# Eight-core attention and feed-forward kernel: order of own-x loads, of the first gelu, of the z tiles before the turning of x1, and of four casts

**Profile.** How to read it: one execution, slowest core, us unless ns; L and a number is a source line. 1 busy time by engine, 2 the same in 40 slices (tenths; PEclk the granted TensorE clock), 3 DMA queues, 4 the chain that set the end, 5 groups by cost and what they waited for, 6 DMA issues and landing times.

```text
span 1750.3 us, 26434 instructions; the slowest of 8 cores (1731.8 to 1750.3 us)
## 1 busy us (share of the span) xinstructions
PE 1586.7 (91%) x8672; PEld 780.5 (45%) x8672; DVE 685.4 (39%) x1394; ACT 620.3 (35%) x1253; POOL 96.2 (5%) x137
## 2 busy tenths in 40 slices
PE   6888999999999999959999959999995999999585
PEld 2444454454445444524444524444542444464232
DVE  2435265355343534414345315334410634541053
ACT  3533624622461246300546201446300344630023
POOL 0111011001000100001000001000000000000000
PEclk9999999999999999989999979999997999999798
DMA  9899979636934592145940344941227244123401
GB/s 291 257 240 170 114 191 139 172 107 153 189 113 147 131 196 70 60 141 185 148 177 25 119 168 135 198 152 61 76 94 257 93 161 151 49 76 118 168 1 48
DMA packets 72046, 242.47 MB, mean 139 GB/s; under 512 B 4960, under 2 KB 10224, under 8 KB 61296
## 3 DMA queue, kind: packets, MB, share of 16 engines
q1 hardware_dynamic: 60320, 190.86, 32.5%
q0 software_dynamic: 11600, 49.93, 19.0%
HBM read 252.40 MB, written 52.43 MB: 174 GB/s over the span
## 4 chain that ended last, share of the span: by engine, by line
PE 84%; DMA 7%; ACT 3%; issue 2%; SPq 1%; DVE 1%; DVEq 1%; POOL 0%; ACTq 0%; POOLq 0%
PE ps L649 26%; PE ps L617 24%; PE ps L702 6%; PE ps L773 6%; PE ps L694 6%; PE ps L601 6%; PE ps L633 3%; DMA x_ring<-xnb 2%; PE ps L804 2%; PE ps L731 2%; DMA x_ring<-xtb 2%; PE ps L591 1%; DMA wf<-xo 1%; SPq L462 1%; ACT p_sb L925 1%
## 5 line engine op out<-in xcount | busy, mean ns | idle before, releaser
L649 PE MATMUL ps<-p_sb,x_ring 128*128 128x512 bf16 (+2 forms) x2304 | 477.5, 366 | 83.7 <-DMA x_ring<-xnb 81.1
L617 PE MATMUL ps<-x_ring,zt 128*128 128x512 bf16 (+3 forms) x2208 | 447.1, 363 | 5.1 <-ACT zt L816 2.7
L649 PEld LDWEIGHTS ps<-p_sb,x_ring 128*128 128x128 bf16 x2304 | 219.9, 99 | 317.5 <-issue 96.9
L953 DVE TENSOR_REDUCE nm<-ps 128x1 f32<-128x512 f32 (+3 forms) x288 | 185.7, 647 | 335.8 <-PE ps L617 335.8
L617 PEld LDWEIGHTS ps<-x_ring,zt 128*128 128x128 bf16 x2208 | 210.6, 98 | 233.4 <-issue 7.0
L826 ACT ACTIVATE p_sb<-ps,nm 128x512 bf16<-128x512 f32 (+3 forms) x288 | 187.5, 651 | 243.0 <-DVE nm L953 242.7
L842 ACT ACTIVATE zt<-ps,b_sb 128x512 bf16<-128x512 f32 x256 | 169.8, 690 | 36.9 <-PE ps L694 34.9
L1083 DVE CAST ot<-ps 128x512 bf16<-128x512 f32 x32 | 22.1, 692 | 358.1 <-PE ps L649 358.1
L702 PE MATMUL ps<-zt,wf 128*128 128x512 bf16 x512 | 148.9, 383 | 13.8 <-ACT zt L842 13.8
L816 ACT ACTIVATE ot<-ps 128x512 bf16<-128x512 f32 x32 | 19.1, 597 | 378.1 <-PE ps L649 378.1
L694 PE MATMUL ps<-p_sb,wf 128*128 128x512 bf16 x512 | 149.1, 383 | 0.6 <-ACT p_sb L816 0.6
(11 more groups left out here) (75 smaller groups left out, 957.6 us busy)
## 6 DMA issues: line engine op xcount, KB each, us to landing
x_ring<-xtb SPq DMA_DIRECT2D x67, 1024.0 KB, 6.8
x_ring<-xnb SPq DMA_DIRECT2D x48, 1024.0 KB, 6.6
xnb<-xn POOLq DMA_DIRECT2D x8, 2048.0 KB, 41.9
out<-x POOLq DMA_DIRECT2D x28, 512.0 KB, 3.9
xtb<-xt POOLq DMA_DIRECT2D x12, 1024.0 KB, 22.3
x_ring<-xnb SPq DMA_DIRECT2D x16, 768.0 KB, 7.8
x<-xo SPq DMA_DIRECT2D x20, 512.0 KB, 7.5
p_sb<-xo SPq DMA_DIRECT2D x12, 512.0 KB, 28.7
```

What stands on the lines that cost most here:

```text
L617: mm = t.matmul(ps[b][:, 0:w], zt[:, ec * 512 + j * 128:ec * 512 + (j + 1) * 128], xs[:, off + ec * 512:off + ec * 512 + w], start=(ec == ...
L649: mm = t.matmul(ps[b][:, q0:512], ring[:, off + k * step:off + k * step + 128], P[:, p0 + q0:p0 + 512], start=(c == 0 and k == 0), stop=(c ...
L953: v.tensor_reduce(nm[:, k:k + 1], src[:, 0:width(g, c, j)], AX.X, ALU.max, negate=True).then_inc(s_nm, 1)
```

**Timings so far.**

| | before |
|---|---|
| median of the runs | 1752.79 us |
| the profiled execution | 1751.83 us, span of its slowest core 1750.3 us |
| spans of the cores | 1731.8 to 1750.3 us |
| TensorE busy | 1586.7 us, 91% |
| VectorE, ScalarE busy | 685.4 us (39%), 620.3 us (35%) |
| granted TensorE clock, mean of the core | 0.964 |
| L633 (turning tiles) idle, waiting for ScalarE's evictions of Wv Wo | 4.5 us |
| an output store (L405), issue to landing | 3.9 us, median |
| an own-x load of 512 KB into x (L494), issue to landing | 7.5 us, median |
| a value load of 1 MB (L443), issue to landing | 6.6 us, median |

**Task.**

```python
q, k, v = x @ Wq, x @ Wk, x @ Wv
scores = where(causal_mask, -inf, q @ k.T)
x = layernorm(x + softmax(scores * 1024 ** -0.5) @ v @ Wo)
P = x @ U1                     # 1024 -> 256
H = gelu(P @ V1 + b1)          # 256 -> 4096
Q = H @ U2                     # 4096 -> 256
x = layernorm(x + Q @ V2 + b2)
```

**Change tried.** SyncE issues the own x of groups 4 to 7 behind the loads of all value stripes, no longer between the stripes 5 and 6. From group 3 on, VectorE does all pieces of the second norm behind the stripes e = 1 and 3. ScalarE does the first gelu ahead of the last exponential of a group. The normed x1 is turned behind five z tiles, no longer six, and two z tiles stand behind the turning. In the first group, four casts of group 1's x (Y[0] to Y[3]) stand behind the evictions of Wv Wo and the turned tiles instead of between them.

```diff
--- before.py
+++ after.py
@@ -112,13 +112,14 @@
         if g == 0:
             turned_x(1, 1)
         if g + 1 < NG:
-            for f in range(6):
+            for f in range(5):
                 z(g + 1, f)
         for j in range(4):
             for h in range(2):
                 put(ring, ring_out, ("xt", g, j, h), "xt")
         if g + 1 < NG:
-            z(g + 1, 6)
+            for f in range(5, 7):
+                z(g + 1, f)
         for rc in range(2):
             put(ring, ring_out, ("p1", g, rc), "p1")
         if g + 1 < NG:
@@ -518,11 +519,11 @@
                     for e in range(2):
                         load_values(g, e, u)
                 for e in range(2, 8):
-                    if e == 6 and g >= 4:
-                        s.wait_ge(d_out, 64 * g)
-                        load_xo(g, x1)
                     for u in range(nu):
                         load_values(g, e, u)
+                if g >= 4:
+                    s.wait_ge(d_out, 64 * g)
+                    load_xo(g, x1)
             for j in range(4):
                 s.wait_ge(s_ln2, 4 * (NG - 1) + j + 1)
                 s.dma_start(out=out_d.ap()[4 * (NG - 1) + j],
@@ -793,7 +794,8 @@
                                              x16[:, c0:c0 + 128], idb[:, :])
                         mm.then_inc(s_full, 1)
                 if more:
-                    z_tile(g + 1, 6)
+                    for f in range(5, 7):
+                        z_tile(g + 1, f)
                 if g == 0:
                     t.wait_ge(d_u1, 16 * 8)
                 for j in range(4):
@@ -832,10 +834,10 @@
                         sc.activation(fac[:, j * 16:j * 16 + ti + 1], nm[:, j * 16:j * 16 + ti + 1],
                                       AF.Exp, bias=nmf[:, j:j + 1], scale=-1.0).then_inc(s_fac, 1)
 
-            def gelus(g):
+            def gelus(g, fcs=range(32)):
                 if g == 0:
                     sc.wait_ge(d_v1, 16 * 3)
-                for fc in range(32):
+                for fc in fcs:
                     b = tile_full(sc, ("h", g, fc))
                     if fc >= 8:
                         sc.wait_ge(s_u2, 31 * g + fc - 7)
@@ -887,16 +889,15 @@
                 for jj in range(2):
                     exps(0, ti, (2 * jj, 2 * jj + 1))
                     cast(BY_ACT[14 + 2 * ti + jj])
-            product_out("w", wvo, 1.0, 0, (0, 2))
-            cast(Y[1])
-            product_out("w", wvo, 1.0, 0, (4,))
-            cast(Y[3])
-            product_out("w", wvo, 1.0, 0, (6,))
+            product_out("w", wvo, 1.0, 0, (0, 2, 4, 6))
             for g in range(NG):
                 if g > 0:
-                    for ti in range(2 * g + 2):
+                    for ti in range(2 * g + 1):
                         exps(g, ti)
-                    gelus(g - 1)
+                    exps(g, 2 * g + 1, range(3))
+                    gelus(g - 1, range(1))
+                    exps(g, 2 * g + 1, range(3, 4))
+                    gelus(g - 1, range(1, 32))
                 for c, j in turn_order(g):
                     if j % 2 == 1:
                         n = width(g, c, j) // 128
@@ -905,6 +906,9 @@
                         sc.activation(blocks(c, j, n),
                                       b[:, 0:n * 128].rearrange("p (n k) -> p n k", k=128),
                                       AF.Copy).then_inc(out_of["turn_act"], 1)
+                if g == 0:
+                    cast(Y[1])
+                    cast(Y[3])
                 for e in range(0, 8, 2):
                     copy_out(("av", g, e), ot[:, e * 512:(e + 1) * 512], "ot_act")
                 if g == 0:
@@ -926,7 +930,8 @@
                                       b[:, 0:512].rearrange("p (n k) -> p n k", k=128),
                                       AF.Copy).then_inc(out_of["xt"], 1)
                 if more:
-                    z_out(g + 1, 6)
+                    for f in range(5, 7):
+                        z_out(g + 1, f)
                 for rc in range(2):
                     copy_out(("p1", g, rc), p1_sb[:, rc * 512:(rc + 1) * 512], "p1")
                 if more:
@@ -1057,11 +1062,7 @@
                 for c, j in order:
                     rescale(g, c, j)
                 if g == 0:
-                    product_out("w", wvo, 1.0, 0, (1, 3))
-                    cast(Y[0])
-                    product_out("w", wvo, 1.0, 0, (5,))
-                    cast(Y[2])
-                    product_out("w", wvo, 1.0, 0, (7,))
+                    product_out("w", wvo, 1.0, 0, (1, 3, 5, 7))
                 else:
                     ffn_middle(g - 1)
                 for c, j in order[:8]:
@@ -1069,6 +1070,9 @@
                         turn_out(g, c, j)
                 if g > 0:
                     ffn_out(g - 1)
+                else:
+                    cast(Y[0])
+                    cast(Y[2])
                 for c, j in order[8:]:
                     if j % 2 == 0:
                         turn_out(g, c, j)
@@ -1082,7 +1086,9 @@
                     src = tile_full(v, ("av", g, e))
                     v.tensor_copy(ot[:, e * 512:(e + 1) * 512], src[:, :]).then_inc(out_of["ot_dve"], 1)
                     if g > 0:
-                        for k in {1: (0, 1, 2), 3: (3, 4, 5), 5: (6, 7), 7: ()}[e]:
+                        early = {1: (0, 1, 2), 3: (3, 4, 5), 5: (6, 7), 7: ()}
+                        late = {1: (0, 1, 2, 3), 3: (4, 5, 6, 7), 5: (), 7: ()}
+                        for k in (early if g < 3 else late)[e]:
                             ln2_piece(g - 1, k)
                 if g == 0:
                     product_out("w", wvo, 1.0, 1, (1, 3))
```

**After the run.** Change in run time: -3.3%.

The changed kernel took 1692.38 us (median of four runs: 1683.9, 1685.7, 1699.0 and 1706.0 us) against 1752.67 us before. The ratio is 0.967 with a 95% interval of 0.957 to 0.976: faster, by about 60 us, where 97 us were forecast. The profiled execution is the one of 1705.98 us; its slowest core spans 1704.4 us, the others 1670.0 to 1692.8 us.

The account below looks back on a forecast made before the run. The prediction took TensorE, busy for 91% of the span, as the bound, its idle time being nearly all that could be won. It summed 81 + 12 + 4 + 2 - 2 = 97 us, so 1752.8 - 97 = 1656 us, range 1642 to 1680.

Parts of the forecast that it names:

- The argument on slack: Groups 4 to 7: own x, last in the queue, could land late, leaving near 1737 us; some 20 us slack against it.
- the 2 us set aside for group 0: Turning of x1 behind five z tiles, not six: group 0 may lose 2 us, subtracted in the sum.
- 4.5 us less about 2 us: First group: the casts' 4.5 us at the turning tiles go; perhaps 2 us come back at the evictions behind them.
- A lower granted clock: Whole kernel: a busier TensorE could be granted a lower clock, giving back a few us; not in the sum.

**Why the prediction was too low by 36 us.**

The direction was right. The forecast was 1656 us, in a range of 1642 to 1680 us, and 1692.4 us was measured.

**Own x behind the value loads: right, and slightly under-sized.** The forecast counted on the 81.1 us for which TensorE waited for values in groups 4 to 7. With this part alone (and the second norm done earlier, which was not tested apart) the kernel took 1665.4 us against 1753.2 us, 88 us less. On core 6 the stripes of groups 4 to 7 shrank by 86.1 us, though the wait there was 76.7 us in the profile: the first matmuls behind each long wait had also run at a lower clock (in the kernel before, core 6, the granted clock was 0.78 in the 8 us behind the wait of group 6, from 1327 to 1335 us, and 1.00 after that). The argument on slack held too: own x of group 6 is issued 27 us before its reader starts.

**The first gelu ahead of the last exponential: wrong in sign, and the main cause of the miss.** The forecast took the wait of TensorE for the first gelu, 13.8 us in seven groups, for a matter of order, and counted 12 us of it as gain. With the gelu order alone put back the kernel took 1664.0 us instead of 1692.4 us, so the part costs 28 us by the medians, and 21 us by the runs in which no pair of cores had a lower clock (about 1663 against 1685 us); alone on the kernel before it made the time 1782.1 us, 31 us longer. From +12 us to a loss of 21 to 31 us is 33 to 43 us, where 36 us were missed. The reason is that ScalarE loads a function table at every change between the exponential and gelu. A gelu between two exponentials makes it load three times instead of once, 1.28 us each, 14 more loads in seven groups. The last exponential ends that much later and holds the PSUM bank that the sixth hidden tile wants (9.6 us in 7 waits), and the second gelu is late as well. Behind the three stops the granted clock is near 1.2 GHz for some 3 us, in which a pair of matmuls takes 1.06 us and not 0.59. The feed-forward stage went from 29.7 us to between 33.0 and 34.6 us in nearly all of the seven groups; of the growth 2.0 us come at full clock and up to 2.9 us from the lower one.

That it is the tables and not the order is shown by the pair with the exponential in the place of gelu: with nothing to reload, the changed order gave stages of 27.6 us and the old one 28.3 us. The forecast's reasoning fits that kernel, which gains 0.7 us a group. It missed the one row that was to be seen in the timeline of ScalarE before: between the last exponential and the first gelu stands a table load of 1.28 us, so of the wait of 2.0 us only 0.5 to 0.7 us was the order's. By the Trainium skill, "ScalarE: Activation LUTs", section "What ACT_TABLE_LOAD costs", a switch to another set of functions takes a load of about 1283 ns; the traces here agree, with a mean of 1283 ns. The page adds a drain of about 1380 ns to each switch; this case shows none, for the exponential starts 1.29 us after the load before it began, and the load 0.02 us after the gelu's end. The page's "Rules for kernel authors" advise to do all of one set before switching, which is what the kernel before did.

**Two z tiles behind the turning of x1: right for the stage.** The wait for ScalarE's copies fell from 5.0 to 1.0 us and the stretch from the product with Wv Wo to the next scores from 34.38 to 33.55 us, 5 us over six groups; 4 us were forecast. The turning behind five z tiles waited for nothing new in group 6, and the 2 us set aside for group 0 were not needed: its stretch went from 42.3 to 42.6 us.

**The casts: the stage gained, the kernel hardly.** 4.5 us less about 2 us were forecast. The start of the first feed-forward stage came 4.3 us earlier on core 6. With the casts put back the kernel took 1686.6 us, against 1692.4 us with them moved; the two runs of the latter in which no pair of cores had a lower clock were 1683.9 and 1685.7 us. So of the gain some 1 to 3 us reach the end in the better runs, and none in the median. Without the gelu order the same shows for the casts and the z tiles together: all of the change but the gelu order took 1664.0 us, own x behind the value loads alone 1665.4 us, so of the 9 us that these two parts took off the stages hardly any reached the slowest core, though the fastest gained 9 us (1642.4 against 1651.8 us). The forecast added gains of single stages as if each reached the end. With the gelu order put back, cores wait for transfers in groups 1 and 2: up to 13.1 us of VectorE for output stores and 4.8 us of TensorE for score chunks; the scores of group 2 took up to 45.4 us, and at most 38.2 us with own x alone. The DMA engines are nearly full in this part of the kernel (DMA share 0.93 from 140 to 310 us in the kernel before), which fits, but no run shows that they set the pace there.

**A lower granted clock: named, but "a few us" was too little.** In two of the four runs of the changed kernel a pair of neighbouring cores had a mean clock of 0.961 to 0.967 where the others had 0.976 to 0.984, and these runs took 1699.0 and 1706.0 us against 1683.9 and 1685.7 us. The median of the four is so about 8 us above these two. The forecast had no term for it in its sum.

The sum, with what the stages of core 6 measured: 1752.7 - 86 (own x) + 26.5 (gelu order) - 5 (z tiles) - 4 (casts) = 1684 us, beside the two runs of 1683.9 and 1685.7 us. The rest to 1692.4 us is the clock of the pairs in the other two runs. That the sum meets the two runs so closely is in part luck: core 6 is not the slowest core, and it leaves out the waits for transfers, which differ from core to core.

**What to carry to other kernels.**

Before an activation is moved past one of another function, look in ScalarE's timeline for the table load between them: a wait that holds a load does not shrink by reordering, and a function put between two of another kind adds two loads, here 2.56 us of ScalarE and, nearly each time, 3.3 to 4.9 us of the matmul stage. Price every part of a mixed change by its own stage, and put one part back when the sum is off: here one part of five undid a third of the gain, and own x behind the value loads without the rest was faster than the whole. Where a queue feeds the engine that bounds the kernel, a load that waits for a late store belongs behind those that wait for nothing.

**What the runs showed of the hardware that was not expected.**

Short stops cost more than their length. A single stop of 1.96 us left the clock at 1.00 in group 6 of core 6 before; stops of 0.59, 1.39 and 1.60 us within 5 us were followed by 3.1 us at 0.54. Over all cores, in the seven feed-forward stages of each, the single stop was followed by a clock near half in 4 of 56 stages of the kernel before (these took 31.4 to 31.5 us, not 29.7), and the three stops in 52 of 54 of the changed kernel (two stages that lay in the stretch at 0.81 are left out). In the other two the clock stayed at 1.00 and the stage took 31.7 us.

In the profiled execution of the changed kernel, cores 0 and 1 were at a granted clock of 0.81 of full speed from 140 to 310 us, while cores 2 and 6 stood at 0.97 and 0.98 (windows, cores 0, 1, 2 and 6 in this order):

```profile
140.00:310.00 170.00, 164.93 (x772) 76.62 (x771) 67.73 (x130) 64.19 (x120) 14.45 (x20) 0.81 0.84 135
```

```profile
140.00:310.00 170.00, 165.30 (x779) 77.34 (x780) 67.75 (x129) 65.57 (x124) 13.43 (x19) 0.81 0.85 138
```

```profile
140.00:310.00 170.00, 162.19 (x882) 81.36 (x900) 76.75 (x144) 75.85 (x153) 13.82 (x19) 0.97 0.91 149
```

```profile
140.00:310.00 170.00, 164.01 (x904) 81.75 (x903) 76.38 (x144) 76.39 (x154) 12.74 (x18) 0.98 0.94 152
```

In the same 170 us core 0 did 772 matmuls and core 6 did 904. This is neither the 2.4 GHz level nor the 1.2 GHz one. The Trainium skill, "TensorE: Matmul & The Clock Gate", section "Seeing it yourself", tells of a limit at 13/16 of the clock, which is 0.81, for a whole die once three of its cores do dense matmuls. The number agrees; the reach does not, for only two of the four cores of the die were held, while the other two stood at 0.97 and 0.96 with TensorE busy for 162 and 164 of the 170 us. Pairs of neighbouring cores with a mean clock 0.01 or more below the rest were seen in 5 of 11 runs of kernels with the four casts moved and in 1 of 24 of kernels without. Two of them were profiled, the one above and one with the exponential in the place of gelu, and in both the pair stood at 0.81 from 140 to 310 us. That the casts, which bring the cores sooner into this stretch, call the low clock forth is thus likely, but it is a count over different kernels and not shown as a cause.
